# Second attention: a third buffer for probabilities and scaled rows, and two scalings moved on VectorE

**Profile.** How to read it: one execution, slowest core, us unless ns; L and a number is a source line. 1 busy time by engine, 2 the same in 40 slices (tenths; PEclk the granted TensorE clock), 3 DMA queues, 4 the chain that set the end, 5 groups by cost and what they waited for, 6 DMA issues and landing times.

```text
span 793.1 us, 15142 instructions
## 1 busy us (share of the span) xinstructions
PE 686.8 (87%) x5080; PEld 505.1 (64%) x5080; DVE 507.5 (64%) x1474; ACT 382.6 (48%) x788; POOL 312.5 (39%) x341
## 2 busy tenths in 40 slices
PE   2889999999999998359999993899999999999983
PEld 1556666666666666359999991566656666565652
DVE  3367777777777776555565545667767686776633
ACT  2455666666666665433444333344343443534332
POOL 3132454545444442516665662416052442603010
PEclk9999999999999999669999997999999999999997
DMA  8200000000000000045222213000101010000001
GB/s 228 79 5 5 18 18 18 20 22 24 21 18 16 15 15 15 32 114 155 92 80 77 80 56 93 28 26 1 54 0 54 1 53 27 0 27 2 26 15 39
DMA packets 51027, 33.15 MB, mean 42 GB/s; under 512 B 14468, under 2 KB 47480, under 8 KB 50712
## 3 DMA queue, kind: packets, MB, share of 16 engines
q1 hardware_dynamic: 45372, 22.35, 10.5%
q0 software_dynamic: 4416, 9.09, 3.2%
q10 hardware_dynamic: 1164, 0.76, 0.4%
HBM read 18.90 MB, written 14.72 MB: 42 GB/s over the span
## 4 chain that ended last, share of the span: by engine, by line
PE 63%; DVE 18%; issue 7%; POOL 5%; ACT 4%; DMA 2%; SPq 0%; POOLq 0%; DVEq 0%; ACTq 0%
PE p_ps_a L1382 10%; PE ps_y L1084 8%; PE p_ps_r L478 4%; PE p_ps_s L467 3%; DVE p_prob L776 3%; PE ps_h L1074 2%; PE ps_h L1075 2%; PE p_ps_r L483 2%; DVE p_top_n L1573 2%; PE ps_h L1076 2%; POOL p_xn L378 2%; PE p_ps_s L1370 2%; PE p_ps_s L1372 2%; PE p_ps_s L1371 2%; PE p_ps_m L522 2%
## 5 line engine op out<-in xcount | busy, mean ns | idle before, releaser
L1502 ACT ACTIVATE p_prob<-p_ps_s,p_top_n 128x1024 f32<-128x1024 f32 x64 | 71.4, 1116 | 148.8 <-PE p_ps_a L1382 89.8
L1382 PE MATMUL p_ps_a<-p_prob,p_xs 128*128 128x512 f32 x256 | 123.0, 604 | 13.0 <-DVE p_xs L1581 13.0
L1573 DVE TENSOR_REDUCE p_top_n<-p_ps_s 128x1 f32<-128x1024 f32 x64 | 77.9, 1217 | 36.6 <-PE p_ps_s L1372 36.6
L1047 POOL DMA_INDIRECT yt_dram<-y_sb,to x74 | 72.2, 976 | 54.1 <-DVE y_sb L1177 38.2
L776 DVE TENSOR_TENSOR p_prob<-p_ps_s,p_causal 128x1024 f32<-128x1024 f32 x64 | 78.0, 1218 | 13.2 <-PE p_ps_s L467 13.2
L352 POOL DMA_INDIRECT xs_dram<-p_send,p_row_i x64 | 62.9, 983 | 40.0 <-ACT p_send L744 18.8
L1382 PEld LDWEIGHTS p_ps_a<-p_prob,p_xs 128*128 128x128 f32 x256 | 45.3, 191 | 52.3 <-issue 42.8
L1084 PE MATMUL ps_y<-w,hid 128*128 x592 | 71.8, 275 | 0.0
L1370 PE MATMUL p_ps_s<-p_x_hi,p_k_hi 128*128 128x512 f32 x128 | 68.0, 531 | 2.7 <-DVE p_k_lo L1587 1.5
L1084 PEld LDWEIGHTS ps_y<-w,hid 128*128 128x128 f32 x592 | 69.0, 192 | 0.0
L1328 POOL TENSOR_TENSOR p_xn<-h,p_rs 128x512 f32<-128x512 f32 x14 | 14.3, 1041 | 127.1 <-DVE p_nm L1594 127.1
(11 more groups left out here) (235 smaller groups left out, 1622.6 us busy)
## 6 DMA issues: line engine op xcount, KB each, us to landing
xe<-xs_dram SPq DMA_DIRECT2D x37, 129.0 KB, 2.2
out<-p_o_sb SPq DMA_DIRECT2D x16, 256.0 KB, 2.3
back<-yt_dram SPq DMA_DIRECT2D x7, 512.0 KB, 4.0
w<-in_L_ffn_w SPq DMA_DIRECT2D x12, 256.0 KB, 5.0
yt_dram<-y_sb,to POOLq DMA_INDIRECT x74
xs_dram<-p_send,p_row_i POOLq DMA_INDIRECT x64, 2.4
we<-in_L_ffn_We SPq DMA_DIRECT2D x4, 256.0 KB, 2.9
be<-in_L_ffn_be SPq DMA_DIRECT2D x1, 1024.0 KB, 5.2
```

Source lines behind the costliest of these rows:

```text
L1047: pool.indirect_dma_start(out=m.yt_dram, in_=y_sb[(j - 1) % NY][:, s, :], in_offset=None, out_offset=bass.IndirectOffsetOnAxis(ap=to[(j - ...
L1382: mm = pe.matmul(half(ps_a, hf), xs[kt % 2][:, :], half(prob[kt % 2], hf), start=(kt == 0), stop=(kt == TPB - 1))
L1502: act.activation(prob[kt % 2][:, :], ps_s[kt % 2][:, :], ACT.Exp, bias=top_n[:, kt:kt + 1], accum_out=sum_s[:, kt:kt + 1]).then_inc(S["exp ...
L1573: dve.tensor_reduce(top_n[:, kt:kt + 1], ps_s[kt % 2][:, :], AXX, ALU.max, negate=True).then_inc(S["top"], 1)
```

**Timings so far.**

| quantity | value |
|---|---|
| time of the profiled execution | 794.94 us |
| its span in the profile | 793.1 us |
| mean granted TensorE clock | 0.963 |
| TensorE (PE) busy | 686.8 us, 87% |
| VectorE (DVE) busy | 507.5 us, 64% |
| ScalarE (ACT) busy | 382.6 us, 48% |
| GpSimd (POOL) busy | 312.5 us, 39% |
| PE, DVE, ACT busy between 600 and 640 us (40 us of the second attention) | 38.05, 29.28, 16.19 us |

**Task.**

```python
def _L1_attn_ref(x, Wq, bq, Wk, bk, Wv, bv):
    q = jnp.einsum('bnd,ed->bne', x, Wq) + bq
    k = jnp.einsum('bnd,ed->bne', x, Wk) + bk
    v = jnp.einsum('bnd,ed->bne', x, Wv) + bv
    scale = jnp.sqrt(jnp.float32(q.shape[-1])) + 1e-06
    scores = jnp.einsum('bqd,bkd->bqk', q, k) / scale
    attn = jax.nn.softmax(scores, axis=1)
    out = jnp.einsum('bqk,bkd->bqd', attn, v)
    return out

h = h + _L1_attn_ref(_layernorm(h, axis=-1), ...)
h = h + _L1_ffn_ref(_layernorm(h, axis=-1), ...)   # one of 16 experts per batch, chosen by the mean row
```

**Modification.**

`prob` and `xs` get three buffers each, used in turn through all batches, and the waits of `exp` and `scaled` for `av` look back three tiles, not two. In VectorE's program `scaled(u, 2)` moves ahead of the statistics of the batch before, and `scaled(u, 6)` ahead of the mean of the batch before and of `top(u, 7)`.

```diff
-    prob = [sb(f"prob{i}", [P, SEQ]) for i in (0, 1)]
-    xs = [sb(f"xs{i}", [P, P]) for i in (0, 1)]
+    NP = 3
+    prob = [sb(f"prob{i}", [P, SEQ]) for i in range(NP)]
+    xs = [sb(f"xs{i}", [P, P]) for i in range(NP)]
...
             for hf in halves:
-                mm = pe.matmul(half(ps_a, hf), xs[kt % 2][:, :], half(prob[kt % 2], hf),
+                i = (8 * u + kt) % NP
+                mm = pe.matmul(half(ps_a, hf), xs[i][:, :], half(prob[i], hf),
                                start=(kt == 0), stop=(kt == TPB - 1))
...
         def exp(u, kt):
-            need(act, S["av"], 8 * u + kt - 1)
+            need(act, S["av"], 8 * u + kt + 1 - NP)
             act.wait_ge(S["top"], 8 * u + kt + 1)
-            act.activation(prob[kt % 2][:, :], ps_s[kt % 2][:, :], ACT.Exp, bias=top_n[:, kt:kt + 1],
+            act.activation(prob[(8 * u + kt) % NP][:, :], ps_s[kt % 2][:, :], ACT.Exp, bias=top_n[:, kt:kt + 1],
                            accum_out=sum_s[:, kt:kt + 1]).then_inc(S["exp"], 1)
...
-            need(dve, S["av"], 8 * u + kt - 1)
-            dve.tensor_scalar(xs[kt % 2][:, :], xn[u % 2][:, kt, :], inv_s[:, kt:kt + 1], None,
+            need(dve, S["av"], 8 * u + kt + 1 - NP)
+            dve.tensor_scalar(xs[(8 * u + kt) % NP][:, :], xn[u % 2][:, kt, :], inv_s[:, kt:kt + 1], None,
                               ALU.mult).then_inc(S["xs"], 1)
...
             if nxt:
                 shift(nm[:, :], nm1[:, :], mv[:, :, 0], rs[:, :], "rs", "nm", u + 1)
+            if cur:
+                scaled(u, 2)
             if prv:
                 dve.wait_ge(S["h3"], 2 * u)
...
                     ins = dve.bn_stats(stat_f[:, q, :], h3[(u - 1) % 2][:, q, :])
                 ins.then_inc(S["st_f"], 1)
             if cur:
-                scaled(u, 2)
                 top(u, 4)
...
             if cur:
                 top(u, 6)
                 scaled(u, 5)
+                scaled(u, 6)
             if prv:
                 dve.wait_ge(S["hT_sb"], 2 * u)
...
             if cur:
                 top(u, 7)
-                scaled(u, 6)
             if prv:
                 dve.wait_ge(S["r_ps"], u)
```

**Predicted.** TensorE was taken to set the pace in the second attention. 13.0 us of idle time plus 2 us of overlap, less 1 us for new waits, gave 14 us: 795.4 to 781.4 us, range 777.5 to 788.

**After the run.** The kernel now needs 2.3% less time.

The changed kernel takes 777.04 us (median of 4 runs, 775.87 to 777.64) beside 795.35 us before: ratio 0.9769, 95% interval 0.9752 to 0.9785, or 18.3 us less. The profiled execution spans 775.5 us beside 793.1.

The account below looks back on a forecast made before the run.

Parts of the forecast that it names:

- Which waits go: Second attention, third and seventh tile of seven batch rounds: TensorE's 14 waits for scaled rows go, worth 13.0 us.
- The size of the overlap: At those 14 waits, weight loads run again under the last matmul: about 0.15 us each, 2 us in all.
- New waits: Second attention: 1 us taken off for short waits where GpSimd's normalised rows or VectorE come just in time.
- the third tile's rows: Second attention: scaled ahead of the statistics, they are there near 574.5, before the scores end at 575.65.
- What the third buffer is for: Seventh tile: the exponential no longer waits for an earlier product, so scaling finds its sum ready; mean and maximum need not slip.
- The way to the other side: Seventh tile: VectorE stands for its exponential, later work slips about 1 us a round, eighth tile waits: 801 us; slower 0.04.

**Why the prediction had the right cause and too small a size.**

The main cause of the 18.3 us is the order on VectorE. Two times in a batch round TensorE stood for rows of a 128x128 tile that VectorE would scale in 0.3 us, because other work stood ahead of that scaling in VectorE's program. With the two scalings moved and the buffers left at two, the kernel took 778.58 us beside 795.69, 17.1 us less; with three buffers as well, 777.04 beside 795.35.

- **Which waits go: right.** The forecast was that the two waits for scaled rows in each of seven rounds, 13.0 us in all, would go, and all 14 did. In six whole rounds, which took 34.50 us each before, the third tile's move alone saved 0.99 us a round and the seventh's alone 1.34.
- **The size of the overlap: the step that failed.** The forecast gave 2 us to weight loads and matmuls that would overlap again, an estimate of 0.15 us at each wait, and then took 1 us off for new waits, 14 us in all. In six whole rounds at full clock TensorE's idle time fell by 11.72 us and its busy time by 3.25 us with the same matmuls: 0.54 us a round, 0.27 us a wait. The wait shown as 1.15 us at the seventh tile was a gap of 1.62 us from the start of the matmul before it, the router's (the small one that chooses a batch's expert from its mean), to that of the product; with the wait gone the gap is 0.19. So 1.43 us come back there. At the third tile 0.79 us shown was 0.96 us (1.19 to 0.23). What counts is the distance between starts, not the idle time in the row. The router's own wait for the mean, shown on the weight load alone (0.69 us), was not in the sum at all; with it gone, in the step from two buffers to three, a round was 0.15 us shorter.
- **New waits: smaller than feared.** Of the 1 us taken off for GpSimd and VectorE coming just in time, 0.35 us was spent, at the eighth tile of the last round. GpSimd did slow VectorE: the third tile's rows, forecast more than 1 us before the scores end, came only 0.18 us ahead of their product. But that was in time. Behind the attention the last router's matmul waited 1.6 us, once, beside 1.3 before.
- **The last round: not in the forecast.** Round 7 fell from 31.51 us (739.97 to 771.48) to 28.71 (724.69 to 753.40) in the profiled executions. Some 1.7 us of that is clock, not schedule: in the kernel before the granted clock averaged 0.57 over 4 us after a wait for GpSimd, and one product and the scores behind it took 4.77 us from start to start instead of 3.11. The changed kernel waits there as long and keeps its clock, so why the dip came is open. Whether it comes in every execution of the kernel before was not tried; no profiled execution of a changed kernel shows it. If it does, the gain without it is near 16.6 us, still more than the 14 forecast.
- **What the third buffer is for: wrong.** The forecast had it that the earlier scaling of the seventh tile finds its sum ready because the exponential no longer waits for a free buffer. With two buffers the exponential waits for the product 3.38 us, as before, and the scaled rows still come in time. The buffer brings 0.15 us a round, where the mean no longer holds the router's matmul, and 0.92 us in the last round, some 1.8 us in all by the rounds. The whole kernels differ the same way (778.58 and 777.04 us), but the intervals of their ratios to the kernel before (0.977 to 0.9803, and 0.9752 to 0.9785) overlap and do not settle it. Buffers alone, with the old order, took 788.65 us beside 795.69, 7.0 us less: they are a second way to part of the same wait, and the two gains do not add.
- **The way to the other side: real, and small.** The fear was that VectorE stands for the seventh exponential and hands the wait to the eighth tile, 801 us. With the seventh scaling moved and two buffers VectorE does stand 1.83 us, but the mean behind it is not due earlier: it waits 0.51 us more for ScalarE's copy. The wait does move to the eighth tile in the last round with two buffers, 1.15 us once.

In the sum of rows, the six rounds give 14.97 us and the last 2.80 of the 17.6 us between the profiled spans (the two profiled executions lie 0.7 us closer together than the medians). Up to round 1 the changed kernel took 0.3 us less, which is within the 1.5 us by which the start of this phase differed from run to run (its first transposes began between 489.38 and 490.89 us in the six profiles). Behind the last round it took 0.5 us more, 0.3 of them at the last router's matmul, for a reason that the rows do not show.

**What to carry to other kernels.**

When an engine that sets the pace waits for a short result of a helper, look at what stands ahead of that result in the helper's program: an order that serves it first, as soon as its input is there, can be worth more than a buffer. Size such a wait by the distance between the starts of the two pieces of work and compare it with the same pair where nothing waits. The idle time in the row can mislead both ways: on the matmuls it was too small here (0.79 and 1.15 us for 0.96 and 1.43), on the router's weight load far too large (0.69 us for 0.15). And a wait that a buffer takes away is worth only what lies behind it: here the exponentials of the kernel before waited 89.8 us for products to free their buffers, and the third buffer added 0.15 us a round once the order was right.

**What the runs showed of the hardware.**

The scaling of a 128x128 tile takes 0.29 us on VectorE, but in this kernel beside a GpSimd pass it lasts until that pass ends: 1.10 us from 571.41, to 572.51, beside a pass from 571.39 to about 572.43 (two of 1.04 us, by the mean of that line), and 1.92 us from 584.16, to 586.08, beside an addition that ends at 585.99. Over the whole kernel the 64 scalings went from 28.1 to 40.6 us with no change in their work (32.5 us with the moves and two buffers), since the earlier place and the earlier exponential put more of them under GpSimd. So these two engines do not meet only at semaphores. In the changed kernel none of this reached TensorE's path. With three buffers and the old order it did: there even a sum of one element a partition took 0.92 us instead of 0.16, to the end of the addition, and 0.56 us of a wait stayed.

The Trainium skill's page "SBUF — State Buffer", in "Who interferes with whom", says that VectorE and GpSimd share a pair of ports under an exclusive lock, and that whichever instruction comes second blocks until the first is done; it names `tensor_scalar` in a two-port mode and instructions with two SBUF inputs. The trace agrees: the scalings beside GpSimd end within 0.1 us of its pass, and so does the sum, which has two inputs. In which mode the scalings ran no run here shows.
